# Diagonal blocks of 32 plain units in a graph attention kernel, and row counts by VectorE

## The chip, the cores and the metric

The kernel runs on one core of a Trainium2 chip. The metric is the device time of one execution in microseconds (us), as the median of several runs. The profile is of one further execution. Engines are named as the profile names them: PE (TensorE) for matmuls, PEld for its weight loads, DVE (VectorE), ACT (ScalarE), POOL (GpSimd) and SP, which issues transfers.

## The reference

`x` has 8192 nodes of 128 numbers, `adj` is an 8192 x 8192 matrix of zeros and ones with about eight ones in a row. What must be computed:

```python
h = jnp.maximum(_layernorm(x, axis=-1), 0.0)
deg = jnp.clip(adj.sum(axis=1), 1.0)
dis = deg ** (-0.5)
diffusion = (dis[:, None] * adj * dis[None, :]) @ h - h
norms = jnp.maximum(jnp.linalg.norm(h, axis=-1), COS_EPS)
sim = h @ h.T / (norms[:, None] * norms[None, :])
attn = softmax(beta * sim * adj, axis=1)
out = x + diffusion + sigmoid(alpha) * (attn @ h - h)
```

So there are two large parts: the attention sums, which need the cosine of every pair of nodes, an exponential, the mask of the adjacency and a product with h; and the diffusion sums, which need the row counts `deg` of the adjacency and a product with the scaled h.

## The kernel before, in words

The nodes are cut into 64 tiles of 128, and these into 8 panels of 8 tiles. The main loop makes the attention sums in steps, one **unit** a step. A unit is a pair (panel, s): the cosines of tile s with the 1024 nodes of the panel, in one step. There are two kinds.

- A **plain** unit: PE makes the cosines (`cosines`, 6 matmuls of 512 columns), ACT the exponentials (`exponential`), DVE applies the mask to 32-bit words (`own_mask` of the vector block, on L1006), ACT rounds the words to their 16-bit head (`own_head`, L740), POOL subtracts to get the 16-bit tail (`own_tail`, L581), and PE multiplies head and tail with h (`own_sums`, 24 matmuls, L1255 to L1258).
- A **mirrored** unit serves the pair of tiles in both directions. ACT and DVE make unmasked words in halves (L733, L747, L995), POOL masks them for the panel's own sums (`own_mask`, L575), PE also turns them with 8 transposes (`turn_word`, L1189), DVE masks the turned words (`back_mask`, L1022), and PE makes 24 more matmuls for the sums of tile s (`back_sums`, L1276 to L1278), which DVE adds to their place (L1032).

Every engine runs its own list in program order. The list `UNITS` sets the order of steps. Tiles come in four groups of 16 (two panels each). For a pair of groups (g, f) with f below g there is a block of 32 mirrored units; for each group there is a diagonal block (g, g), of 24 units before: 8 plain, 8 mirrored, 8 plain. Blocks run in the order (0,0), (1,0), (1,1), (2,0), (2,1), (2,2), (3,0), (3,1), (3,2), (3,3). In step n PE makes the cosines of unit n, the back sums of unit n-2 and the own sums that `SUMS_AT` puts there: those of n-2 among mirrored units, of n-3 among plain ones. The lists of the other engines are written in the same steps; POOL's tail of unit n-2 must be done before DVE masks unit n, since they share buffers.

The adjacency comes in 32 chunks (a panel by 16 tiles, cast to 8-bit floats on the way), loaded by POOL's queue into three places (`load_rows`, L504, four transfers a chunk, at steps in `LOADS`). DVE transposes each chunk in four quarters (`turn`, L960, at steps in `TURNS`), and SP stores the quarters for the second half of the kernel. The ones in each of a chunk's 32 rows of 512 bytes are counted too: either ACT sums rows (`ROWS_A`), or POOL adds four rows onto themselves twice (`halve_rows`, L592 and L593) and DVE sums the bytes that are left (`sum_bytes`, L966; at steps in `SUMS_H`). A one has the byte 56.

The layer norm of panels 0 and 1 is done before the loop, that of the others inside it, spread over steps after a start in `LATE` by the offsets in `PLACES`; `QUARTERS` are the steps in which PE turns four tiles of their unit vectors. After the loop come the diffusion sums, 4096 matmuls on L1320.

Of the kernel before, what the change touches and what calls it, by code (L numbers as in the profile page):

```python
# [14 lines left out]
def gnn_block_kernel(nc, x, adj, alpha, beta, out):  # L15
# [21 lines left out]
    PT = 8  # L37
# [14 lines left out]
    for g in range(CH):  # L52
# [5 lines left out]
        UNITS += [(2 * g, s) for s in range(16 * g, 16 * g + 8)]  # L58
        UNITS += [(2 * g + 1, s) for s in range(16 * g, 16 * g + 16)]
    END = len(UNITS)  # L60

    def mirrored(n):
        return 0 <= n < END and UNITS[n][1] // PT < UNITS[n][0]
# [15 lines left out]
    for n in range(END):  # L79
        SUMS_AT.setdefault(n + (2 if mirrored(n) or mirrored(n + 1) else 3), []).append(n)  # L80
# [13 lines left out]
    ROWS_A = {}  # L94

# [9 lines left out]
    def plan_sums(k, whole, halved):  # L105
# [3 lines left out]
        for part, pos in enumerate(halved):  # L109
            SUMS_H[pos] = (k, (4 if whole else 0) + part)  # L110

    for base, g, f, first, second in BLOCKS:
# [15 lines left out]
        else:  # L128
            ORDER += [(2 * g, g), (2 * g + 1, g)]
            plan_turns(base, k, [(-1, 0, 0, "F"), (1, 0, 1, "F"), (3, 0, 2, "M"), (5, 0, 3, "M"), (7, 1, 0, "F"), (9, 1, 1, "F"),  # L130
                                 (13, 1, 2, "F"), (17, 1, 3, "F")])
            if g == 0:
                plan_loads(2, [1, 2, 3, 4])
            plan_loads(k + 3, [base + 12, base + 13, base + 14, base + 15])
            if g == 0:
                plan_loads(k + 4, [base + 23, base + 24, base + 25, base + 26])
                plan_sums(k, (), range(base + 4, base + 12))
                plan_sums(k + 1, (), [*range(base + 12, base + 16), base + 16, base + 18, base + 20, base + 22])
            else:
                plan_loads(k + 4, [base + 16, base + 17, base + 18, base + 19])  # L140
                plan_sums(k, range(base - 8, base), range(base - 4, base))
                plan_sums(k + 1, (), range(base + 8, base + 16))
# [49 lines left out]
    def stores_before(i):  # L192
# [27 lines left out]
    with ctx:  # L220
# [56 lines left out]
        rows_turn = [kb4(4 * s, 4).bitcast(u32).rearrange("p (a h r v) -> p h v a r", h=2, r=32, v=2) for s in range(RS)]  # L277
# [1081 lines left out]
```

## Time and profile before

| what | value |
|---|---|
| time, median of 3 runs | 1827.91 us (1827.75 to 1829.83) |
| time of the profiled execution | 1829.32 us, span 1826.9 us |
| busy over the span | PE 96%, PEld 82%, DVE 66%, ACT 53%, POOL 62% |
| the chain that ended last | PE 78%, POOL 4%, DVE 3%, ACT 2% |
| main loop | from 26.31 us to about 1369 us |

A share of busy time is a mean over stages with different limits. PE records overlap (a matmul of 128 columns is recorded as 0.22 us and the next starts 0.056 us later), so PE's times are read from starts. Matmuls on L1226 are the first cosines of a unit that follows a plain one, those on L1222 of a unit that follows a mirrored one, so the start of each first cosine marks a step.

### The profile page before, as it was taken

How to read it: one execution, taken by the hardware profiler on the slowest of the kernel's cores; microseconds unless marked ns; L12 is line 12 of the kernel's file. 1: busy time of each engine (PE TensorE's matmuls, PEld its weight loads, DVE VectorE, ACT ScalarE, POOL GpSimd, SP SyncE). 2: the span in 40 equal slices, each digit the busy share in tenths (PEclk: the TensorE clock that was granted, in tenths of full speed). 3: DMA queues.
4: the chain of work that ended last, by engine and by line, in shares of the span. 5: the costliest groups of instructions: out<-in, count | busy, mean ns of one | idle time of the engine just before them, and what ended most of it. 6: DMA issues, size and time to landing. Idle time of an engine off the chain costs nothing.

```text
span 1826.9 us, 48090 instructions
## 1 busy us (share of the span) xinstructions
PE 1756.5 (96%) x20042; PEld 1489.9 (82%) x20042; DVE 1203.3 (66%) x1777; ACT 965.3 (53%) x1481; POOL 1140.4 (62%) x1118
## 2 busy tenths in 40 slices
PE   6889999999999999999999999999999999999999
PEld 4667788778888888778888888888778888888888
DVE  5668877778888887778888878887769511011111
ACT  6659678677667678677666666658663000000000
POOL 8889898777899898778888788787760400000000
PEclk9999999999999999999999999999999999999999
DMA  9978899294988798495997797885247554455530
GB/s 136 168 124 140 122 127 112 66 144 112 142 98 138 126 141 96 69 141 120 137 102 128 116 132 109 148 118 77 87 170 275 174 205 159 168 182 205 174 105 13
DMA packets 177946, 242.18 MB, mean 133 GB/s; under 512 B 24004, under 2 KB 147140, under 8 KB 173636
## 3 DMA queue, kind: packets, MB, share of 16 engines
q0 software_dynamic: 141440, 67.12, 46.6%
q1 hardware_dynamic: 30148, 158.87, 23.2%
q10 hardware_dynamic: 6144, 13.11, 2.6%
q8 instruction: 161, 2.64, 0.6%
q14 instruction: 53, 0.43, 0.1%
HBM read 364.90 MB, written 75.50 MB: 241 GB/s over the span
## 4 chain that ended last, share of the span: by engine, by line
PE 78%; POOL 4%; DVE 3%; ACT 2%; issue 1%; DVEq 0%; POOLq 0%; ACTq 0%
PE banks L1320 22%; PE banks L1189 10%; PE banks L1255 5%; PE banks L1258 5%; PE banks L1257 5%; PE banks L1276 5%; PE banks L1278 5%; PE banks L1277 5%; PE banks L1224 5%; PE banks L1223 5%; PE banks L1222 5%; POOL arena L581 2%; DVE counts L1127 2%; ACT arena L740 1%; ACT arena L747 1%
## 5 line engine op out<-in xcount | busy, mean ns | idle before, releaser
L575 POOL TENSOR_TENSOR arena<-arena 128x1024 f32<-128x1024 f32 x224 | 530.5, 2368 | 158.4 <-DVE arena L995 157.6
L733 ACT ACTIVATE banks<-banks,consts 128x512 f32<-128x512 f32 (+1 forms) x512 | 406.7, 794 | 342.2 <-PE banks L1224 299.3
L995 DVE SCALAR_TENSOR_TENSOR arena<-banks,consts,arena 128x512 f16<-128x512 f32 x448 | 358.9, 801 | 106.2 <-ACT arena L747 106.0
L1255 PE MATMUL banks<-h,arena 128*128 128x129 f16 x2304 | 407.4, 221 | 9.3 <-POOL arena L581 7.6
L1258 PE MATMUL banks<-h,arena 128*128 128x129 f16 x2304 | 406.8, 221 | 0.0
L1257 PE MATMUL banks<-hlo,arena 128*128 128x128 f16 x2304 | 406.7, 220 | 0.0
L747 ACT ACTIVATE arena<-banks,consts 128x512 f16<-128x512 f32 x448 | 379.1, 846 | 15.9 <-POOL arena L575 1.2
L1022 DVE TENSOR_TENSOR arena<-banks,arena 128x1024 f32<-128x1024 f32 x224 | 271.2, 1211 | 100.3 <-issue 94.7
L1276 PE MATMUL banks<-h,arena 128*128 128x129 f16 x1792 | 317.5, 222 | 3.1 <-issue 2.7
L1278 PE MATMUL banks<-h,arena 128*128 128x129 f16 x1792 | 317.4, 219 | 0.0
L1277 PE MATMUL banks<-hlo,arena 128*128 128x128 f16 x1792 | 317.3, 218 | 0.0
L1189 PE MATMUL banks<-ident,arena 128*128 128x128 f32 x1792 | 272.6, 275 | 23.9 <-DVE arena L995 23.9
L1189 PEld LDWEIGHTS banks<-ident,arena 128*128 128x128 f32 x1792 | 206.2, 141 | 73.8 <-DVE arena L995 33.8
L1152 DVE SCALAR_TENSOR_TENSOR arena<-banks,ends,arena 128x128 f32<-128x128 f32 x128 | 38.9, 347 | 319.7 <-PE banks L1320 318.5
L1255 PEld LDWEIGHTS banks<-h,arena 128*128 128x128 f16 x2304 | 226.6, 98 | 23.8 <-POOL arena L581 16.0
L1257 PEld LDWEIGHTS banks<-hlo,arena 128*128 128x128 f16 x2304 | 226.7, 98 | 5.1 <-issue 1.7
L1320 PE MATMUL banks<-uT_hi,arena 128*128 128x256 f16 x2048 | 224.9, 273 | 2.6 <-DVE uT_hi L1124 2.6
L1258 PEld LDWEIGHTS banks<-h,arena 128*128 128x128 f16 x2304 | 226.6, 98 | 0.0
L1320 PE MATMUL banks<-uT_lo,arena 128*128 128x256 f16 x2048 | 225.0, 273 | 0.0
L1320 PEld LDWEIGHTS banks<-uT_hi,arena 128*128 128x128 fp8e4 x2048 | 200.3, 98 | 25.9 <-issue 2.8
L1320 PEld LDWEIGHTS banks<-uT_lo,arena 128*128 128x128 fp8e4 x2048 | 200.4, 98 | 23.2
L1276 PEld LDWEIGHTS banks<-h,arena 128*128 128x128 f16 x1792 | 174.4, 97 | 30.6 <-issue 3.7
(148 smaller groups left out, 2733.8 us busy)
## 6 DMA issues: line engine op xcount, KB each, us to landing
at_scratch<-arena SPq DMA_DIRECT2D x128, 512.0 KB, 5.5
arena<-at_scratch SPq DMA_DIRECT2D x32, 2048.0 KB, 8.9
arena<-adj_in_dram POOLq DMA_DIRECT2D x120, 512.0 KB, 13.0
arena<-at_scratch SPq DMA_DIRECT2D x24, 512.0 KB, 9.5
arena<-adj_in_dram POOLq DMA_DIRECT2D x16, 256.0 KB, 20.0
h_scratch<-asb SPq DMA_DIRECT2D x8, 512.0 KB, 9.0
arena<-h_scratch SPq DMA_DIRECT2D x8, 512.0 KB, 6.2
arena<-h_scratch ACTq DMA_DIRECT2D x8, 512.0 KB, 3.8
```

What stands on the lines that cost most here:

```text
L575: nc.gpsimd.tensor_tensor(own_words[n % 3], words[n % 2], at8[F_OF[n] % 2][:, :, UNITS[n][1] % B], ALU.mult).then_inc(own_masked, 1)
L733: nc.scalar.activation(cos_at[SLOT[n]][:, of, :], cos_at[SLOT[n]][:, of, :], ACT.Exp, bias=ebias[:, 0:1], scale=ab[:, 1:2]).then_inc(exp_d ...
L747: nc.scalar.activation(halves16(words[n % 2])[:, HALF * half:HALF * (half + 1), 1], cos_at[SLOT[n]][:, half, :], ACT.Identity, bias=cneg). ...
L995: nc.vector.scalar_tensor_tensor(out=w[:, :, 0], in0=cos_at[SLOT[n]][:, half, :], scalar=cneg, in1=w[:, :, 1], op0=ALU.add, op1=ALU.subtra ...
L1189: return nc.tensor.transpose(turned[:, t // 4, P * (t % 4):P * (t % 4 + 1)], words[n % 2][:, P * t:P * (t + 1)], ident32[:, :])
L1255: nc.tensor.matmul(acc_ps[:, bank, col:col + P + 1], head[:, of], h1[:, s, 0:P + 1], start=(first and t % 3 == 0), stop=False, skip_group_ ...
L1257: nc.tensor.matmul(acc_ps[:, bank, col:col + P], head[:, of], hlo[:, s, :], start=False, stop=False, skip_group_check=True)
L1258: last = nc.tensor.matmul(acc_ps[:, bank, col:col + P + 1], tail[:, of], h1[:, s, 0:P + 1], start=False, stop=final, skip_group_check=True)
L1276: nc.tensor.matmul(back_ps[:, 0:P + 1], w[:, of, 1], h1[:, source, 0:P + 1], start=(t == 0), stop=False, skip_group_check=True)
L1277: nc.tensor.matmul(back_ps[:, 0:P], w[:, of, 1], hlo[:, source, :], start=False, stop=False, skip_group_check=True)
L1278: last = nc.tensor.matmul(back_ps[:, 0:P + 1], w[:, of, 0], h1[:, source, 0:P + 1], start=False, stop=(t == PT - 1), skip_group_check=True)
L1320: return nc.tensor.matmul(tile_sums(panel, t), slot8[k % SL][:, 2 * (j // 8) + j % 8 // B, t * P:(t + 1) * P, j % B], y[s // 32][:, s % 32 ...
```

## The change

All diagonal blocks are made of 32 plain units (both panels with all 16 tiles of the group), so 32 mirrored units go and 64 plain ones come: 320 steps instead of 288, 192 mirrored and 128 plain. In five chunks (both of block (0,0), the second of each other diagonal block) the rows are no longer halved by POOL: a new function `sum_rows` lets DVE sum two rows of 512 bytes in one operation, 16 operations a chunk, at steps in the new list `ROWS_V`. Own sums of the last plain units before a mirrored one come a step earlier. The steps of transposes, loads and the late layer norm are new.

```diff
         BLOCKS.append((len(UNITS), g, g, 2 * g, 2 * g + 1))
-        UNITS += [(2 * g, s) for s in range(16 * g, 16 * g + 8)]
-        UNITS += [(2 * g + 1, s) for s in range(16 * g, 16 * g + 16)]
+        UNITS += [(panel, s) for panel in (2 * g, 2 * g + 1) for s in range(16 * g, 16 * (g + 1))]
...
     def mirrored(n):
-        return 0 <= n < END and UNITS[n][1] // PT < UNITS[n][0]
+        return 0 <= n < END and UNITS[n][1] // 16 < UNITS[n][0] // 2
...
-        SUMS_AT.setdefault(n + (2 if mirrored(n) or mirrored(n + 1) else 3), []).append(n)
+        SUMS_AT.setdefault(n + (2 if mirrored(n) or mirrored(n + 1) or mirrored(n + 2) else 3), []).append(n)
...
+    def plan_rows(k, places):
+
+        for i, pos in enumerate(places):
+            ROWS_V.setdefault(pos, []).append((k, 2 * i))
...
             ORDER += [(2 * g, g), (2 * g + 1, g)]
-            plan_turns(base, k, [(-1, 0, 0, "F"), (1, 0, 1, "F"), (3, 0, 2, "M"), (5, 0, 3, "M"), (7, 1, 0, "F"), (9, 1, 1, "F"),
-                                 (13, 1, 2, "F"), (17, 1, 3, "F")])
+            plan_turns(base, k, [(-1, 0, 0, "F"), (1, 0, 1, "F"), (5, 0, 2, "F"), (9, 0, 3, "F"), (13, 1, 0, "F"), (17, 1, 1, "F"),
+                                 (21, 1, 2, "F"), (25, 1, 3, "F")])
             if g == 0:
                 plan_loads(2, [1, 2, 3, 4])
             plan_loads(k + 3, [base + 12, base + 13, base + 14, base + 15])
+            plan_loads(k + 4, [base + 28, base + 29, base + 30, base + 31])
             if g == 0:
-                plan_loads(k + 4, [base + 23, base + 24, base + 25, base + 26])
-                plan_sums(k, (), range(base + 4, base + 12))
-                plan_sums(k + 1, (), [*range(base + 12, base + 16), base + 16, base + 18, base + 20, base + 22])
+                plan_rows(k, [0, 1, 2, 3, 4, 4, 5, 6, 6, 7, 8, 8, 9, 10, 10, 11])
+                plan_rows(k + 1, range(12, 28))
             else:
-                plan_loads(k + 4, [base + 16, base + 17, base + 18, base + 19])
                 plan_sums(k, range(base - 8, base), range(base - 4, base))
-                plan_sums(k + 1, (), range(base + 8, base + 16))
+                plan_rows(k + 1, [base + pos for pos in (0, 2, 3, 4, 6, 7, 8, 10, 11, 12, 14, 15, 16, 18, 19, 20)])
...
-    LATE = {3: 3, 2: 14, 4: 30, 5: 37, 7: 100, 6: 122}
+    LATE = {3: 0, 2: 22, 4: 42, 5: 49, 7: 112, 6: 134}
...
+            def sum_rows(k, row):
+                panel, cc = ORDER[k]
+                dve.wait_ge(rows_loaded[k % RS], 16 * Q * (k // RS + 1))
+                with nc.allow_low_precision(reason="whole numbers up to 512 times 56"):
+                    nc.vector.tensor_reduce(out=row_counts[:, panel, row:row + 2, cc], in_=rows_bytes[k % RS][:, row:row + 2, :],
+                                            axis=AX.X, op=ALU.add).then_inc(rows_summed, 1)
...
                 if n in TURN_AT:
                     turn(TURN_AT[n])
+                for k, row in ROWS_V.get(n, ()):
+                    sum_rows(k, row)
```

Those who wait for counted rows (the loads into a freed place, the reload of h, the sum over all rows) now wait for the new semaphore `rows_summed` as well. The offsets in `PLACES` for panels 3 and 2 are spread wider, and `QUARTERS` moves with them.

What this does to DVE's list at the start of block (0,0), before (L1006 is the mask of a plain unit, L960 a transpose of a chunk's quarter, L932 statistics of panel 3, L966 the sum of halved rows):

```order
L1006 SCALAR_TENSOR_TENSOR arena<-banks,consts,arena 128x1024 x2
L960 STREAM_TRANSPOSE arena<-arena 128x1024
L1006 SCALAR_TENSOR_TENSOR arena<-banks,consts,arena 128x1024 x2
L960 STREAM_TRANSPOSE arena<-arena 128x1024
L932 BN_STATS stats<-asb 128x6 x4
L1006 SCALAR_TENSOR_TENSOR arena<-banks,consts,arena 128x1024 x2
L960 STREAM_TRANSPOSE arena<-arena 128x1024
```

And now (L1027 is the mask, L974 the transpose, L946 the statistics, L991 the new sum of two rows):

```order
L1027 SCALAR_TENSOR_TENSOR arena<-banks,consts,arena 128x1024
L991 TENSOR_REDUCE counts<-arena 128x2
L946 BN_STATS stats<-asb 128x6 x4
L1027 SCALAR_TENSOR_TENSOR arena<-banks,consts,arena 128x1024
L974 STREAM_TRANSPOSE arena<-arena 128x1024
L991 TENSOR_REDUCE counts<-arena 128x2
L1027 SCALAR_TENSOR_TENSOR arena<-banks,consts,arena 128x1024
L991 TENSOR_REDUCE counts<-arena 128x2
L1027 SCALAR_TENSOR_TENSOR arena<-banks,consts,arena 128x1024
L991 TENSOR_REDUCE counts<-arena 128x2
```

A sum of rows stands behind nearly every mask, the first one behind the mask of unit 0, and the statistics of panel 3 stand three steps earlier.

POOL's list through the middle and the end of block (1,1), before (L575 masks a mirrored unit, L504 loads a quarter of a chunk, L592 and L593 halve rows, L581 is the tail of a plain unit):

```order
L575 TENSOR_TENSOR arena<-arena 128x1024
L504 DMA arena<-adj_in_dram 32x32x512
L592 TENSOR_TENSOR half_sums<-arena 128x256
L593 TENSOR_TENSOR half_sums<-half_sums 128x4x32
L581 TENSOR_TENSOR arena<-arena 128x1024
L504 DMA arena<-adj_in_dram 32x32x512
L581 TENSOR_TENSOR arena<-arena 128x1024
L504 DMA arena<-adj_in_dram 32x32x512
L581 TENSOR_TENSOR arena<-arena 128x1024
L504 DMA arena<-adj_in_dram 32x32x512
```

And now, at the end of that block (L595 is the tail of a plain unit, L518 the load, L589 the mask of a mirrored unit):

```order
L518 DMA arena<-adj_in_dram 32x32x512
L595 TENSOR_TENSOR arena<-arena 128x1024 x13
L518 DMA arena<-adj_in_dram 32x32x512
L595 TENSOR_TENSOR arena<-arena 128x1024
L518 DMA arena<-adj_in_dram 32x32x512
L595 TENSOR_TENSOR arena<-arena 128x1024
L518 DMA arena<-adj_in_dram 32x32x512
L595 TENSOR_TENSOR arena<-arena 128x1024
L518 DMA arena<-adj_in_dram 32x32x512
L589 TENSOR_TENSOR arena<-arena 128x1024
```

The halving is gone from the block. One chunk's four loads, which stood beside mirrored units, now stand behind the tails of units 12 to 15 of the block; the other chunk's, which stood behind the first four of the last eight plain units, now stand behind the last four.

## Rows read from the trace of the kernel before

**Rows 1.** Busy time by stage, for five blocks: (0,0), (1,0), (1,1), (2,2), (3,3).

```profile
core 0: us, PE busy (x) PEld busy (x) DVE busy (x) ACT busy (x) POOL busy (x), PEclk, DMA share, GB/s
26.31:135.09 108.78, 87.44 (x912) 63.46 (x913) 69.93 (x98) 66.41 (x90) 91.25 (x116) 0.94 1.06 150
135.09:302.92 167.83, 160.71 (x1964) 133.95 (x1965) 136.34 (x214) 138.38 (x250) 150.78 (x192) 0.99 0.86 122
302.92:394.06 91.14, 87.90 (x1023) 68.77 (x1020) 65.14 (x76) 61.93 (x78) 71.94 (x54) 0.98 0.74 102
...
708.68:799.94 91.26, 87.97 (x1022) 68.84 (x1020) 66.19 (x79) 59.12 (x69) 69.34 (x50) 0.98 0.72 99
...
1271.54:1369.00 97.46, 90.84 (x1077) 71.81 (x1075) 66.47 (x90) 62.74 (x80) 65.56 (x43) 0.98 0.36 133
```

**Rows 2.** PE in order of time, plain units of (1,1), then mirrored ones of (2,1).

```profile
321.76 0.38 PE L1226 MATMUL banks<-uT_hi 128*128 128x512 f16 x1
...
324.41 0.38 PE L1226 MATMUL banks<-uT_hi 128*128 128x512 f16 x1
...
639.73 0.61 PE L1189 MATMUL banks<-ident,arena 128*128 128x128 f32 x4
640.17 0.38 PE L1222 MATMUL banks<-uT_hi 128*128 128x512 f16 x1
...
645.06 0.38 PE L1222 MATMUL banks<-uT_hi 128*128 128x512 f16 x1
```

**Rows 3.** PE in order of time, from plain to mirrored: inside (1,1), then at its end.

```profile
327.06 0.38 PE L1226 MATMUL banks<-uT_hi 128*128 128x512 f16 x1
...
332.60 0.63 PE L1189 MATMUL banks<-ident,arena 128*128 128x128 f32 x4 [2.73 <-DVE arena L995]
...
339.63 0.38 PE L1222 MATMUL banks<-uT_hi 128*128 128x512 f16 x1
...
394.06 0.38 PE L1226 MATMUL banks<-uT_hi 128*128 128x512 f16 x1
...
405.29 0.38 PE L1222 MATMUL banks<-uT_hi 128*128 128x512 f16 x1
```

**Rows 4.** POOL in order of time, the last two tails before that first place.

```profile
328.13 4.24 POOL L581 TENSOR_TENSOR arena<-arena 128x1024 f16<-128x1024 f32 x2 [0.52 <-ACT arena L740]
```

**Rows 5.** DVE in order of time, masks and a transpose among plain units of (1,1).

```profile
322.16 1.28 DVE L1006 SCALAR_TENSOR_TENSOR arena<-banks,consts,arena 128x1024 f32<-128x1024 f32 x1 [0.36 <-POOL arena L581]
323.36 1.24 DVE L960 STREAM_TRANSPOSE arena<-arena 128x1024 uint32<-128x1024 uint32 x1
325.11 1.28 DVE L1006 SCALAR_TENSOR_TENSOR arena<-banks,consts,arena 128x1024 f32<-128x1024 f32 x1 [0.51 <-POOL arena L581]
```

**Rows 6.** Groups by line: the two reductions along a row that DVE does.

```profile
L966 DVE TENSOR_REDUCE counts<-half_sums 128x4 uint16<-128x512 uint8 x232 | 156.5, 674 | 0.8 <-POOL half_sums L593 0.8
...
L1108 DVE TENSOR_REDUCE arena<-counts 128x256 f32<-128x1024 uint16 x1 | 1.2, 1207 | 0.0
```

**Rows 7.** POOL in order of time, tails with loads between them, block (1,1).

```profile
384.06 2.29 POOL L581 TENSOR_TENSOR arena<-arena 128x1024 f16<-128x1024 f32 x1
386.16 1.11 POOL L504 DMA_DIRECT2D arena<-adj_in_dram  x1
386.97 2.45 POOL L581 TENSOR_TENSOR arena<-arena 128x1024 f16<-128x1024 f32 x1
```

**Rows 8.** Busy time in block (0,0) of halving (DVE's part first), of tails, of masks.

```profile
26.31:142.00 115.69, 10.40 (x16) 20.35 (x32) 0.93 1.01 146
...
26.31:142.00 115.69, 35.69 (x16) 0.93 1.01 146
...
26.31:142.00 115.69, 18.89 (x8) 0.93 1.01 146
```

**Rows 9.** POOL's waits from 26 to 140 us: total, times, longest.

```profile
POOL arena L581 <- ACT arena L740: 9.3, 6, 3.4
POOL arena L575 <- DVE arena L995: 4.9, 5, 2.3
```

**Rows 10.** Transfers issued from 12 to 13.3 us, the last of chunk 0: landing time.

```profile
arena<-adj_in_dram POOLq DMA_DIRECT2D x2, 256.0 KB, 21.5
```

More of the change, by code:

```diff
@@ L94, in gnn_block_kernel @@
     ROWS_A = {}
+    ROWS_V = {}
     def plan_turns(base, k, places):
@@ L152, in rows_to, with pairs_to @@
         return sum(2 for kk, _ in ROWS_A.values() if kk <= k)
+    def pairs_to(k):
+        return sum(1 for ops in ROWS_V.values() for kk, _ in ops if kk <= k)
     def halves_to(k):
@@ L194, in stores_before @@
         return sum(1 for m in range(i) if SLOTS_OF_AT[m] == SLOTS_OF_AT[i])
-    LATE = {3: 3, 2: 14, 4: 30, 5: 37, 7: 100, 6: 122}
+    LATE = {3: 0, 2: 22, 4: 42, 5: 49, 7: 112, 6: 134}
     RANK = {p: i for i, p in enumerate([0, 1] + list(LATE))}
-    PLACES = {p: (4, 5, 5, 6, 7, 10, 11, 12, 13, 14) if p == 3 else (4, 6, 6, 8, 9, 12, 13, 15, 15, 17) for p in LATE}
-    QUARTERS = {20: (3, 0), 22: (3, 1), 34: (2, 0), 36: (2, 1), 58: (4, 0), 60: (4, 1), 74: (5, 0), 76: (5, 1),
-                146: (7, 0), 148: (7, 1), 162: (6, 0), 164: (6, 1)}
+    PLACES = {p: {3: (4, 7, 7, 11, 12, 16, 17, 20, 20, 24), 2: (4, 7, 7, 9, 10, 13, 14, 16, 16, 18)}.get(p, (4, 6, 6, 8, 9, 12, 13, 15, 15, 17))
+              for p in LATE}
+    QUARTERS = {27: (3, 0), 29: (3, 1), 43: (2, 0), 45: (2, 1), 67: (4, 0), 69: (4, 1), 75: (5, 0), 77: (5, 1),
+                163: (7, 0), 165: (7, 1), 171: (6, 0), 173: (6, 1)}
     QUARTER_COUNT = {pq: i + 1 for i, pq in enumerate(QUARTERS[e] for e in sorted(QUARTERS))}
@@ L277, in gnn_block_kernel @@
         rows_turn = [kb4(4 * s, 4).bitcast(u32).rearrange("p (a h r v) -> p h v a r", h=2, r=32, v=2) for s in range(RS)]
+        rows_bytes = [kb4(4 * s, 4).bitcast(mybir.dt.uint8).rearrange("p (a l) -> p a l", l=HALF) for s in range(RS)]
         rows_words = [kb4(4 * s, 4).bitcast(u32).rearrange("p (r l) -> p r l", l=P) for s in range(RS)]
@@ L356, in gnn_block_kernel @@
         rows_counted = sem("rows_counted")
+        rows_summed = sem("rows_summed")
         merged = sem("merged")
@@ L455, in _ @@
                         sp.wait_ge(rows_counted, rows_to(k))
+                        sp.wait_ge(rows_summed, pairs_to(k))
                         sp.wait_ge(half_made, halves_to(k))
@@ L463, in _ @@
             sp.wait_ge(rows_counted, rows_to(CHUNKS))
+            sp.wait_ge(rows_summed, pairs_to(CHUNKS))
             sp.wait_ge(half_made, halves_to(CHUNKS))
@@ L499, in load_rows @@
                     pool.wait_ge(at_ready, turns_of(k - RS)[-1] + 1)
-                    pool.wait_ge(half_made, halves_to(k - RS))
+                    pool.wait_ge(rows_summed, pairs_to(k - RS))
+                    if halves_to(k - RS):
+                        pool.wait_ge(half_made, halves_to(k - RS))
                     if rows_to(k - RS):
@@ L1107, in _ @@
                     dve.wait_ge(merged, len(MERGES))
+                    dve.wait_ge(rows_summed, pairs_to(CHUNKS))
                     nc.vector.tensor_reduce(out=rowsums, in_=row_counts.rearrange("p m r k -> p (m r) k"), axis=AX.X,
```

## The prediction

> **What bounds the kernel now.** I read the busy time by stage first, block by block, then PE in order of time inside a few blocks, then the engines that PE waits for there. Among mirrored units PE is the bound: its first cosines come 4.89 us apart (640.17 to 645.06), and so they stand, step after step, through blocks (2,0) to (3,2). Among plain units it is too, at 2.65 us (321.76 to 324.41) [rows 2]. So time is lost where the kinds meet, and in the first blocks: (0,0) took 108.78 us, while 16 plain and 8 mirrored units are 81.5 us of PE's work at these rates; (1,1) and (2,2) took 91.1 and 91.3 for the same work, (3,3) with its end 97.5 [rows 1].
>
> The dearest meeting is a plain unit before a mirrored one. From 327.06 to 339.63 PE did a plain step (2.65), a mirrored one (4.89) and four more turns (0.44, 639.73 to 640.17) [rows 2]; that is 7.98 us of work in 12.57 us, so 4.6 us went, 2.73 of it in one wait for DVE's masks [rows 3]. The end of (1,1), 394.06 to 405.29, lost 3.25 us in the same way [rows 3]. Such a place stands twice in (0,0), (1,1) and (2,2) and once in (3,3): seven before, three after, since the diagonal blocks now hold no mirrored unit.
>
> **The change, part by part.**
>
> *PE's work.* 64 plain units come and 32 mirrored ones go: 64 x 2.65 - 32 x 4.89 = +13.1 us, 3.3 us a block [rows 2]. This is certain as long as plain steps hold 2.65 us. Taken alone, the change is a loss.
>
> *Meetings that go.* In (1,1), (2,2) and (3,3) the inner one goes: -4.6 us each [rows 3], -13.8 us.
>
> *Meetings that stay.* At the end of (1,1) and (2,2) own sums of one unit now come a step earlier, into PE's wait. Own sums are half of a plain step (24 matmuls of 128 columns beside 6 of 512), 1.3 us. Their tail is ready: the last two tails started at 328.13 and took 4.24, so the first was done at 330.2 [rows 4], and PE waited until 332.60 [rows 3]. They save 1.3 us. Against it, four loads now stand behind the last four tails. A tail with a load takes 386.97 - 384.06 = 2.91 us on POOL, a tail alone 2.10 (384.06 to 386.16) [rows 7], and 2.91 is 0.26 over PE's step. The end before had such loads a few units earlier. I take 0.4 us for their place: -0.9 us a block, -1.8 us. Bounds: -1.3 and +1.0 (four times 0.26).
>
> *Loads in the middle.* The other four loads stood beside mirrored units, where POOL has 4.89 us for a step; behind plain tails they cost 4 x 0.26 = 1.0 us a block if nothing absorbs it [rows 2, 7], and nothing if PE's extra turns of unit vectors there give POOL the time. I take 1.0: +2.0 us. Panel 5's last late steps on ACT also move into (1,1): +0.5 us.
>
> *Row sums on DVE.* The trace has no sum of two rows of 512 bytes. DVE's sum of 512 bytes is recorded at 674 ns, and a reduction of 1024 16-bit values at 1207 ns [rows 6]. The new operation reads 1024 bytes: 1.21 us recorded. Records overlap: behind the mask that starts at 322.16 and is recorded as 1.28 us, the transpose starts at 323.36 [rows 5], so a mask takes 1.20 us of DVE's time and the new sum 1.13. Below, nothing speaks for less than the 0.6 us of half the data; above, bytes could be slower than 16-bit values, but the 512 bytes of rows 6 show no sign of it. A plain step of DVE is then 1.20 + 1.13 = 2.33 us, or 1.20 + 1.16 with a transpose (its record of 1.24 less the same 0.08); the two never stand in one step outside block (0,0). It fits into PE's 2.65 us, into the time in which DVE waits for POOL today (0.36 and 0.51 us in rows 5, more where no transpose stands). So in (1,1), (2,2) and (3,3) the sums cost nothing; they would begin to cost at 1.45 us each.
>
> The Trainium skill, VectorE: DVE Perf Modes, section "The DRAIN you can't avoid", says that the next VectorE operation doesn't start until the pipe is empty. By that, block (0,0) would take about 5 us more than I say (the last rival). The trace disagrees: the transpose started 0.08 us before the record of the mask ended [rows 5].
>
> *Block (0,0).* Here POOL works hardest, 91.25 of 108.78 us [rows 1], and I follow it from its first tail to its last, which ends with the block. 16 more tails are +33.6 us at 2.10 [rows 7]; 8 masks of mirrored units go, -18.9, and 16 halvings, -20.4 [rows 8]; three more loads fall into the stretch, +2.4 [rows 7]. The late layer norm in it is the same (all of panel 3, the first parts of panel 2). Sum: -3.3 us. POOL's waits there were 9.3 + 4.9 = 14.2 us [rows 9]. Some go, because the late work is spread wider and no mirrored chain is left. One comes: the sum behind the mask of unit 0 needs all of chunk 0, whose last transfers, issued before 13.3 us, land 21.5 us later [rows 10], so about 34 us; until then DVE can't mask unit 1, and POOL is some 3 us without work. DVE, with 32 masks, 32 sums, ten transposes and about 6 us of the rest (92 us from 34 us on), is close behind POOL and will make it wait in steps with two sums (3.5 us). I take 12.3 us of waits, -1.9 us, and the block at -5.2 us. Bounds: waits of 6.5 us (the first two alone), -11 us; waits of 17.5 us, no gain.
>
> *Block (1,0).* It took 167.83 us for 32 x 4.89 = 156.5 us of units [rows 1, 2]; the rest is late work of panels 2, 4 and 5 on POOL. Their steps shift by some units against the loads, and panel 4's products and panel 5's roots now fall among four loads. The first meeting gains 1.3 us, the collision costs about as much: 0, from -3 to +4.
>
> *Sum.* 13.1 - 3.3 (the part of (0,0), which is in its own term) - 13.8 - 1.8 + 2.0 + 0.5 - 5.2 + 0 = -8.5 us. The profiled execution took 1829.3 us, 1.4 over the median, so it would be 1820.8 and the median **1819.4 us**. Mirrored blocks and the diffusion sums behind the loop stay as they are.
>
> **The rivals.**
>
> *It gains more.* If PE covers the last meetings and POOL's waits in (0,0) fall to the first two, 6 us more go there and 2 to 3 at the meetings: 1811 us. For it: wider spread of the late work. Against: DVE is nearly as full as POOL in (0,0).
>
> *It gains nothing.* If (0,0) ends where it did and the collisions in (1,0) cost their 4 us, 1819.4 + 5.2 + 4 = 1828.6 us. For it: +13.1 us are sure, and the gains are waits that can return.
>
> *VectorE becomes the bound of plain steps (slower).* If a sum takes 1.6 us, a step of DVE is 2.80 us: 48 steps of three blocks lose 0.15 us each, 7 us, and 32 sums of block (0,0) 0.47 each, 15 us: 1841 us. It decides from 1.45 us a sum. Against it: both rows of the reductions, and a mask that is released by POOL, not by DVE [rows 5, 6].
>
> *DVE's operations don't overlap.* If each ran for the whole of its record, a step of DVE would be 1.28 + 1.21 = 2.49 us, 0.16 over what I take; PE's step would still cover it in three blocks, and block (0,0) would lose 32 x 0.16 = 5 us, its whole gain: 1824.6 us. Rows 5 speak against it, with the transpose 0.08 us into the mask's record. It is what the section of the skill named above would have.
>
> **How the numbers follow.** A measurement of this kernel can tell about 0.2% (3.7 us) from no change. The forecast has 0.5, with a range of its own from 1813 to 1825; more gain 0.2; nothing 0.17; VectorE as the bound 0.10; no overlap 0.03. Below 1824.2 lie nearly all of the forecast and the gain: faster 0.69. Within 0.2%: the case of nothing and the edges, 0.19. Slower 0.12. The range must hold the first three cases but for their ends: 1807 to 1830 us.
>
> **What the profile would show.** First cosines of plain units 2.65 us apart through the middle of (1,1), (2,2) and (3,3), with the new sums at about 1.2 us recorded; 3.1 where PE also makes four turns of unit vectors. Three places with a wait of PE for DVE before turns, of 1.5 to 2.7 us, in place of seven. First cosines of block (1,0) at about 130 us, not 135.1. (1,1) near 90 us, (1,0) near 168. The prediction is wrong if plain steps come 2.8 us apart or more, if DVE waits long for chunk 0 or another chunk's landing, or if POOL's late work holds PE in (1,0) by more than before.

## The result and the profile after

The changed kernel took 1832.10 us, median of 14 runs (1829.47 to 1833.78), against 1828.45 us of the kernel before on the same chip (14 runs, 1827.33 to 1829.83): a ratio of 1.0020, 95% interval 1.0012 to 1.0029. It is slower by 3.65 us where 8.5 us less had been forecast. The profiled execution took 1833.78 us, its span is 1832.0 us: 5.0 us over the profiled span of before, and it is with this difference that the accounts below are made.

Busy time by stage, for the blocks (0,0), (1,0), (1,1), (2,2) and (3,3) of the changed kernel, each from its first cosine to that of the next block (the last one to the end of the last cosine). It answers to [rows 1], whose last row reached 7.8 us further:

```profile
core 0: us, PE busy (x) PEld busy (x) DVE busy (x) ACT busy (x) POOL busy (x), PEclk, DMA share, GB/s
26.38:129.53 103.15, 89.97 (x897) 60.10 (x897) 91.69 (x99) 76.39 (x89) 87.09 (x85) 0.94 1.11 157
129.53:303.78 174.25, 161.84 (x1966) 135.17 (x1965) 135.58 (x212) 138.00 (x246) 149.00 (x188) 0.98 0.85 120
303.78:394.21 90.43, 89.60 (x1006) 65.10 (x1004) 74.98 (x69) 72.97 (x83) 77.02 (x55) 1.00 0.61 94
709.16:803.13 93.97, 90.61 (x1006) 66.16 (x1004) 75.54 (x71) 69.24 (x69) 72.00 (x39) 0.98 0.57 91
1274.98:1366.26 91.28, 88.28 (x971) 63.69 (x969) 73.98 (x78) 66.16 (x64) 65.71 (x33) 0.98 0.33 122
```

Set beside the same stretches of before, with the prediction's terms added up by block:

| block | before | after | difference | forecast |
|---|---|---|---|---|
| (0,0) | 108.78 | 103.15 | -5.6 | -5.2 |
| (1,0) | 167.83 | 174.25 | +6.4 | 0 |
| (1,1) | 91.14 | 90.43 | -0.7 | 3.3 - 4.6 - 0.9 + 1.0 + 0.5 = -0.7 |
| (2,2) | 91.26 | 93.97 | +2.7 | 3.3 - 4.6 - 0.9 + 1.0 = -1.2 |
| (3,3) to the last cosine | 89.69 | 91.28 | +1.6 | 3.3 - 4.6 = -1.3 |

The mirrored blocks behind (1,1) and the stretch behind the loop differ by 0.6 us in all. So (1,1) is in sum as forecast, and 13 of the 13.5 us missed lie in three places: (2,2), (3,3), and (1,0).

In block (1,1) the steps are as they were to be. PE's first cosines of plain units (two a unit, one for each half of 512 columns), which answer to [rows 2]:

```profile
351.21 0.38 PE L1250 MATMUL banks<-uT_hi 128*128 128x512 f16 x1
...
353.86 0.38 PE L1250 MATMUL banks<-uT_hi 128*128 128x512 f16 x1
...
356.51 0.38 PE L1250 MATMUL banks<-uT_hi 128*128 128x512 f16 x1
```

They come 2.65 us apart. DVE in the same stretch (answers to [rows 5]; L1027 is the mask, L991 the new sum), and below it the group of all new sums from the groups by line (answers to [rows 6]):

```profile
351.90 1.28 DVE L1027 SCALAR_TENSOR_TENSOR arena<-banks,consts,arena 128x1024 f32<-128x1024 f32 x1 [0.40 <-POOL arena L595]
353.10 1.21 DVE L991 TENSOR_REDUCE counts<-arena 128x2 uint16<-128x1024 uint8 x1
354.94 1.28 DVE L1027 SCALAR_TENSOR_TENSOR arena<-banks,consts,arena 128x1024 f32<-128x1024 f32 x1 [0.63 <-POOL arena L595]
```

```profile
L991 DVE TENSOR_REDUCE counts<-arena 128x2 uint16<-128x1024 uint8 x80 | 96.3, 1208 | 2.7 <-DMA arena<-adj_in_dram 2.7
```

The sum is recorded at 1208 ns, as estimated, DVE waits for POOL behind it, and one wait for chunk 0 of 2.7 us (about 3 us without work for POOL had been worked out from it) is all that the sums wait for.

**Block (2,2).** PE's waits in it: what waited, for what, total, times, longest. In the kernel before the same block had one wait of 2.7 us for the masks on L995, at its inner meeting.

```profile
engine line waited for: us in total, times, longest us
PE banks L1279 <- DVE asb L1008: 3.3, 1, 3.3
```

L1008 is `add_acc`, which adds the finished own sums of a panel to their place, so that PE may begin those of the next panel. DVE, in order of time, around it (L974 is a transpose of a chunk's quarter):

```profile
763.43 1.24 DVE L974 STREAM_TRANSPOSE arena<-arena 128x1024 uint32<-128x1024 uint32 x1
765.30 1.28 DVE L1027 SCALAR_TENSOR_TENSOR arena<-banks,consts,arena 128x1024 f32<-128x1024 f32 x1 [0.64 <-POOL arena L595]
766.50 1.21 DVE L991 TENSOR_REDUCE counts<-arena 128x2 uint16<-128x1024 uint8 x1
767.63 1.35 DVE L1008 TENSOR_TENSOR asb<-banks,asb 128x387 f32<-128x387 f32 x3
```

And PE there: the last product of the old panel, the first product of the new one, and a cosine behind it.

```profile
763.46 0.22 PE L1282 MATMUL banks<-h,arena 128*128 128x129 f16 x1
...
768.33 0.22 PE L1279 MATMUL banks<-h,arena 128*128 128x129 f16 x1 [3.29 <-DVE asb L1008]
...
769.74 0.63 PE L1250 MATMUL banks<-uT_hi 128*128 128x512 f16 x1
```

The old panel's sums are complete just after 763.5 us, but the addition stands in DVE's list behind the mask of a later unit, which itself waits for POOL, and behind a row sum: it starts at 767.63, and PE gets on at 768.33. Then a second loss: the cosines take 0.63 us instead of 0.38. The granted clock of these stretches (columns as in the first fence, PEclk third from the end):

```profile
768.30:769.60 1.30, 1.27 (x23) 1.30 (x24) 1.30 (x3) 0.00 (x0) 1.30 (x1) 1.00 1.14 235
769.74:773.00 3.26, 3.26 (x15) 1.61 (x14) 1.56 (x2) 0.45 (x1) 0.20 (x1) 0.50 1.19 164
774.00:779.30 5.30, 5.30 (x64) 3.88 (x62) 4.49 (x4) 4.00 (x5) 3.71 (x2) 1.00 1.03 85
```

The clock stays at its upper level of 2.4 GHz for 1.3 us behind the wait, is at 1.2 GHz for 3.3 us, and is back: some 1.6 us of work lost. The two steps took 6.17 and 4.26 us where 5.3 would do for both; (3,3) has the same pair with 5.19 and 4.21, behind a wait of 2.3 us. Together that is 9.2 us.

The inner meetings of the kernel before had lost their time in the same two parts. Behind the wait for the masks stood a stretch at 1.2 GHz, in (1,1), (2,2) and (3,3) (columns as above):

```profile
333.20:336.50 3.30, 3.30 (x13) 1.69 (x11) 1.86 (x2) 1.60 (x2) 2.45 (x2) 0.50 0.00 0
739.40:742.70 3.30, 3.27 (x16) 2.03 (x15) 2.02 (x3) 2.08 (x3) 2.91 (x2) 0.50 0.02 5
1302.60:1305.90 3.30, 3.30 (x22) 2.40 (x21) 1.93 (x2) 2.51 (x4) 3.17 (x3) 0.50 0.00 0
```

So the 4.6 us of a meeting were a wait of 2.7 us and a fallen clock, and in (2,2) and (3,3) another wait, with a fallen clock behind it, took their place: 5.1 and 4.1 us.

**Block (1,0).** PE's waits around its beginning, before and after:

```profile
PE banks L1226 <- DVE uT_lo L1068: 4.5, 1, 4.5
PE banks L1189 <- DVE arena L995: 1.1, 2, 0.9
```

```profile
PE banks L1279 <- POOL arena L595: 4.0, 1, 4.0
PE banks L1213 <- DVE arena L1016: 0.6, 1, 0.6
```

Before, PE stood 4.5 us ahead of the block's first cosine, for panel 3's unit vectors. After, that cosine is early, but right behind it PE stands 4.0 us for a tail of POOL: the first cosine had moved across the loss, and the loss was still there. POOL's last tail of block (0,0), before and after, comes only 2.6 us earlier:

```profile
139.73 2.13 POOL L581 TENSOR_TENSOR arena<-arena 128x1024 f16<-128x1024 f32 x1
```

```profile
134.18 2.12 POOL L595 TENSOR_TENSOR arena<-arena 128x1024 f16<-128x1024 f32 x1
...
137.12 2.26 POOL L595 TENSOR_TENSOR arena<-arena 128x1024 f16<-128x1024 f32 x1
```

PE's wait of 4.0 us is for the tail before the last, which is done at 136.3. Part of the first step of (1,0) is clock as well: the granted clock is 0.50 from 134.8 to 141.5 us, in the kernel before from 135.2 to 138.5.

First cosines a few units on, after and then before, show how the gain of 5.6 us shrinks:

```profile
165.99 0.38 PE L1246 MATMUL banks<-uT_hi 128*128 128x512 f16 x1
...
219.74 0.38 PE L1246 MATMUL banks<-uT_hi 128*128 128x512 f16 x1
...
303.78 0.38 PE L1246 MATMUL banks<-uT_hi 128*128 128x512 f16 x1
```

```profile
167.53 0.38 PE L1222 MATMUL banks<-uT_hi 128*128 128x512 f16 x1
...
220.84 0.38 PE L1222 MATMUL banks<-uT_hi 128*128 128x512 f16 x1
```

At the seventh unit of (1,0) it is 1.5 us (167.53 and 165.99), at the seventeenth 1.1 (220.84 and 219.74). The second half of the block then takes 82.1 us before (to 302.92) and 84.0 after (to 303.78).

### The profile page after: what moved, and what is told of

Read it like the earlier page. It is cut to its first block, busy times and chain, and to the rows that moved or that the text cites. A ratio compares the mean times of both kernels' runs of the same rounds, so it can differ in the third digit from the quotient of the medians.

```text
span 1832.0 us, 47776 instructions
## 1 busy us (share of the span) xinstructions
PE 1770.6 (97%) x19978; PEld 1478.9 (81%) x19978; DVE 1253.3 (68%) x1753; ACT 1006.2 (55%) x1481; POOL 1155.0 (63%) x1070
## 4 chain that ended last, share of the span: by engine, by line
PE 74%; POOL 6%; DVE 4%; issue 3%; ACT 2%; DVEq 0%; POOLq 0%; ACTq 0%
PE banks L1344 22%; PE banks L1213 8%; PE banks L1279 5%; PE banks L1282 5%; PE banks L1281 5%; PE banks L1300 4%; PE banks L1302 4%; PE banks L1301 4%; PE banks L1248 4%; PE banks L1247 4%; PE banks L1246 4%; POOL arena L595 3%; DVE counts L1151 2%; PE banks L1250 1%; PE banks L1252 1%
## 5 line engine op out<-in xcount | busy, mean ns | idle before, releaser
L747 ACT ACTIVATE banks<-banks,consts 128x512 f32<-128x512 f32 (+1 forms) x512 | 434.6, 849 | 324.3 <-PE banks L1248 251.5
L589 POOL TENSOR_TENSOR arena<-arena 128x1024 f32<-128x1024 f32 x192 | 456.3, 2377 | 129.0 <-DVE arena L1016 128.4
L1279 PE MATMUL banks<-h,arena 128*128 128x129 f16 x2560 | 452.3, 221 | 20.9 <-POOL arena L595 13.8
L1016 DVE SCALAR_TENSOR_TENSOR arena<-banks,consts,arena 128x512 f16<-128x512 f32 x384 | 307.7, 801 | 86.8 <-ACT arena L761 86.7
L761 ACT ACTIVATE arena<-banks,consts 128x512 f16<-128x512 f32 x384 | 325.2, 847 | 13.2 <-POOL arena L589 0.7
L595 POOL TENSOR_TENSOR arena<-arena 128x1024 f16<-128x1024 f32 x128 | 278.7, 2189 | 73.7 <-ACT arena L754 73.5
L1279 PEld LDWEIGHTS banks<-h,arena 128*128 128x128 f16 x2560 | 251.4, 98 | 43.1 <-POOL arena L595 23.6
L1043 DVE TENSOR_TENSOR arena<-banks,arena 128x1024 f32<-128x1024 f32 x192 | 232.2, 1209 | 78.9 <-issue 76.8
L1281 PEld LDWEIGHTS banks<-hlo,arena 128*128 128x128 f16 x2560 | 251.5, 98 | 12.6 <-issue 0.8
L1282 PEld LDWEIGHTS banks<-h,arena 128*128 128x128 f16 x2560 | 251.5, 98 | 0.0
L1213 PE MATMUL banks<-ident,arena 128*128 128x128 f32 x1536 | 233.0, 274 | 6.4 <-DVE arena L1016 6.1
L1213 PEld LDWEIGHTS banks<-ident,arena 128*128 128x128 f32 x1536 | 176.4, 141 | 49.4 <-DVE arena L1016 15.0
```

The costliest lines, as they stand in the source:

```text
L589: nc.gpsimd.tensor_tensor(own_words[n % 3], words[n % 2], at8[F_OF[n] % 2][:, :, UNITS[n][1] % B], ALU.mult).then_inc(own_masked, 1)
L595: nc.gpsimd.tensor_tensor(own_planes[n % 3][:, 1, :], words[n % 2], own_planes[n % 3][:, 0, :], ALU.subtract).then_inc(own_masked, 1)
L747: nc.scalar.activation(cos_at[SLOT[n]][:, of, :], cos_at[SLOT[n]][:, of, :], ACT.Exp, bias=ebias[:, 0:1], scale=ab[:, 1:2]).then_inc(exp_d ...
L761: nc.scalar.activation(halves16(words[n % 2])[:, HALF * half:HALF * (half + 1), 1], cos_at[SLOT[n]][:, half, :], ACT.Identity, bias=cneg). ...
L1213: return nc.tensor.transpose(turned[:, t // 4, P * (t % 4):P * (t % 4 + 1)], words[n % 2][:, P * t:P * (t + 1)], ident32[:, :])
L1279: nc.tensor.matmul(acc_ps[:, bank, col:col + P + 1], head[:, of], h1[:, s, 0:P + 1], start=(first and t % 3 == 0), stop=False, skip_group_ ...
```

## The experiments

Every kernel here is the changed kernel with the edit shown. Each group of runs was measured beside runs of the kernel before on the same chip, and differences are taken to that median; the changed kernel stands at +3.65. The intervals reach 1.6 to 2.9 us to each side, so a difference to the changed kernel of less than about 2.3 us (two intervals of 1.6) is not clear of noise.

| edit | median, us | to before, us | ratio, 95% interval | to the changed kernel, us |
|---|---|---|---|---|
| addition one unit earlier | 1825.69 | -3.30 | 0.9971 to 0.9989 | -7.0 |
| three row sums later | 1829.94 | +0.95 | 0.9991 to 1.0009 | -2.7 |
| panel 2's roots earlier | 1832.03 | +3.04 | 1.0007 to 1.0024 | -0.6 |
| panels 4 and 5 earlier | 1829.98 | +0.99 | 0.9996 to 1.0013 | -2.7 |
| addition, and panels 4 and 5 | 1823.22 | -5.21 | 0.9956 to 0.9979 | -8.9 |
| panel 2's roots later | 1838.52 | +10.09 | 1.0043 to 1.0068 | +6.4 |
| loads of (0,0) later | 1831.31 | +2.88 | 1.0006 to 1.0023 | -0.8 |
| row sums of 16 bytes a row | 1825.90 | -2.53 | 0.9980 to 0.9997 | -6.2 |
| addition, panels 4 and 5, loads | 1820.72 | -8.35 | 0.9940 to 0.9965 | -12.0 |
| own sums late again | 1834.96 | +5.89 | 1.0021 to 1.0038 | +2.2 |
| row sums twice | 1894.39 | +65.32 | 1.0336 to 1.0368 | +61.7 |

**The addition earlier.**

```diff
-                    if last in SUMS_AT.get(n - 1, ()):
+                    if last in SUMS_AT.get(n if not mirrored(last) and not mirrored(last + 1) else n - 1, ()):
```

> Among plain units VectorE adds the finished own sums of a panel one unit earlier in its list, ahead of one mask and one row sum; nothing else moves. Theory A (TensorE's own sums of the first unit of the new panel wait for that addition, which stands too late in VectorE's list): the two long steps in block (2,2), 6.17 and 4.26 us in the changed kernel, and those in (3,3), 5.19 and 4.21 us, fall to 2.65 to 3.1 us each, which gives back 7 to 9 us: about 1823 to 1825 us. Rival B (VectorE is late there for its row sums or GpSimd for its loads, and the addition only stands behind them): the steps stay over 4 us and the total changes by less than 2 us.

7.0 us came back, theory A. PE's waits in block (2,2) of this kernel (columns as above):

```profile
PE banks L1250 <- DVE arena L1027: 0.4, 1, 0.4
PE banks L1279 <- POOL arena L595: 0.2, 1, 0.2
```

The wait for L1008 is gone, and with it the stretch at half clock: the pairs of steps take 3.58 and 2.66 us in (2,2), 2.97 and 2.66 in (3,3), 8.0 us less in all. The addition now stands ahead of the mask, still behind the transpose; it runs while PE makes cosines.

**The row sums around it later.**

```diff
-                plan_rows(k + 1, [base + pos for pos in (0, 2, 3, 4, 6, 7, 8, 10, 11, 12, 14, 15, 16, 18, 19, 20)])
+                plan_rows(k + 1, [base + pos for pos in (0, 2, 3, 4, 6, 7, 8, 10, 11, 12, 14, 15, 16, 22, 23, 24)])
```

> The three row sums at units 18, 19 and 20 of a diagonal block behind the first are moved to units 22, 23 and 24, so that none stands near the addition of the own sums of the panel; the addition stays in its place. Theory A (the place of the addition is the cause): only the row sum directly ahead of the addition, 1.13 us, comes out of TensorE's wait, in two blocks, and perhaps part of the half-clock stretch behind it: 2 to 4 us faster than the changed kernel. Rival B (the row sums are the cause): nearly all of the 9 us that the two places lose comes back, 1823 to 1825 us.

2.7 us, theory A. One row sum less stands ahead of the addition, and the wait in (2,2) falls by just that much:

```profile
PE banks L1279 <- DVE asb L1008: 2.2, 1, 2.2
```

No half clock followed it in this profile, so the profiled loop is 5.5 us shorter; that the clock held can't be put down to the edit, since with the own sums late (the last run below) it also held behind the full 3.3 us. Behind the loop a wait of PE for DVE grew from 1.2 to 2.8 us; its cause stays open.

**Panel 2's roots earlier, later, and the loads.** Three edits at the beginning of (1,0); each stands alone.

```diff
-... 2: (4, 7, 7, 9, 10, 13, 14, 16, 16, 18)
+... 2: (4, 6, 6, 9, 10, 13, 14, 16, 16, 18)
...
-... 2: (4, 7, 7, 9, 10, 13, 14, 16, 16, 18)
+... 2: (4, 7, 9, 10, 11, 14, 15, 16, 16, 18)
...
-            plan_loads(k + 4, [base + 28, base + 29, base + 30, base + 31])
+            plan_loads(k + 4, [base + pos + 3 * (g == 0) for pos in (28, 29, 30, 31)])
```

> One step of panel 2's late work on GpSimd (the roots that ScalarE's next step waits for) is issued one unit earlier, at the end of block (0,0). Theory A (the first long step of block (1,0), 10.24 us where the units before and behind take 4.89, is ScalarE waiting 3.7 us for these roots behind GpSimd's loads): that step falls to 6 to 7.5 us, block (1,0) takes 170 to 172 us instead of 174.25, the total is 2.5 to 4 us shorter. Rival B (the work in front of the roots is late anyway, so that GpSimd reaches them no sooner, or block (0,0) ends later by as much): the time stays within 1 us of the changed kernel.

Theory A fell: ScalarE's wait for the roots shrank from 3.73 to 0.81 us, and the step took 10.40 us as before. The roots were done 3.2 us sooner, and the tail that now stood behind them, not ahead, came 2.7 us later; PE still waited 3.3 us for tails.

> The roots of panel 2's late layer norm (10 operations on GpSimd, 3.05 us) move from unit 29 to unit 31, behind the last plain tail of block (0,0), and ScalarE's step that needs them one unit later. Issuing them one unit earlier had left the long first step of block (1,0) as it was (10.40 us). Theory A (GpSimd itself is behind there: plain tails with loads take 2.9 us for each 2.65 us of TensorE, and the roots are pushed in front of tails that TensorE waits for): the step falls to 7 to 8 us, a part returns at the next steps, and the total is 1.5 to 3 us shorter than the changed kernel. Rival B (it is ScalarE's chain, not GpSimd's backlog, that makes the step long): no gain, or a loss of 1 to 2 us where ScalarE now waits at the first mirrored unit.

This came out worse than either theory. The step fell to 6.42 us, so GpSimd's queue does set it; but ScalarE then waited 4.35 us for the roots, in front of the exponentials of the next unit, whose step took 9.98 us, and two later steps 7.48 and 6.77. The 3 us of roots are paid in GpSimd's queue when they stand ahead of the tails, and in ScalarE's when they stand behind them.

> The four loads behind the last four plain tails of block (0,0) are issued at units 31 to 34, the place relative to the block's end where they stood in the kernel before; other blocks keep theirs. Theory A (GpSimd is behind at the end of the first block): three loads of 0.85 us leave the stretch ahead of the first mirrored unit, the long step of 10.24 us falls by 2 to 2.6 us and the total by 1.5 to 2.5 us. Rival B (the loads are covered there, and what is long is the chain from the last plain unit to the first mirrored one): within 0.5 us. Rival C (the rows then land too late for their turns at unit 38): the gain is given back there.

The step fell to 8.50 us, and PE's wait for the tail from 4.0 to 2.7 us:

```profile
PE banks L1279 <- POOL arena L595: 2.7, 1, 2.7
PE banks L1213 <- DVE arena L1016: 1.4, 4, 0.6
```

In the profiled loop that is 1.3 us (1364.62 against 1365.88 for the start of the last cosine); the medians, 0.8 us apart, lie within their uncertainty. The step fell by 1.7 us, a little under theory A's 2 to 2.6, and the loop by 1.3 where A had 1.5 to 2.5 in all. So the trace speaks for theory A at a smaller size, and the medians decide nothing: the loads that the prediction priced in (1,1) and (2,2) cost something where POOL was behind already, in (0,0).

**Panels 4 and 5 at their old places.**

```diff
-    LATE = {3: 0, 2: 22, 4: 42, 5: 49, 7: 112, 6: 134}
+    LATE = {3: 0, 2: 22, 4: 38, 5: 45, 7: 112, 6: 134}
```

> The late layer norms of panels 4 and 5 start four units earlier, at the places in block (1,0) where they stood in the kernel before, relative to that block's first unit. Theory A (steps 58 to 63 of the changed kernel lose 5.7 us, against 3.8 in the kernel before, because products and roots of these panels now fall among four loads): about 2 us come back, in block (1,0). Rival B (the loss of (1,0) has only to do with its first steps and with panel 2): no change beyond 0.5 us, or a loss where panel 4 now starts nearer to panel 2.

2.7 us, theory A. The second half of (1,0) takes 82.14 us (219.35 to 301.49), as in the kernel before:

```profile
219.35 0.38 PE L1246 MATMUL banks<-uT_hi 128*128 128x512 f16 x1
...
301.49 0.38 PE L1246 MATMUL banks<-uT_hi 128*128 128x512 f16 x1
```

(1,1) also gained 1.1 us. The pairs in (2,2) and (3,3) took 10.20 and 9.25 us, 0.2 less than in the changed kernel: their loss is another.

**Both, and all three.** The edits are those shown above.

> The earlier addition of own sums and the places of panels 4 and 5 of the kernel before, together. Theory A (the two losses are apart from each other in place and cause): the gains add, 6.4 + 2.1 = 8.5 us under the changed kernel, about 1823.6 us and 5 us under the kernel before. Rival B (block (2,2) takes part of the gain of block (1,0) back, as it did when the late work was moved alone, where the two long steps there grew to 7.30 and 2.90 us): 1825 us or more.

> The earlier addition, panels 4 and 5 at their old places, and the four loads of block (0,0) at units 31 to 34. Alone these three gave 6.4, 2.1 and 0.8 us against the changed kernel; the first two together gave 8.9. Theory A (three separate places): about 1822.4 us, 6 us under the kernel before; the first step of block (1,0) is 8.5 us instead of 9.9. Rival B (the loads' gain is taken back in block (1,0), where panel 4 now starts earlier): 1823 us or more.

Theory A in both: -8.9 and -12.0 us to the changed kernel, the second 8.35 us under the kernel before (about 6 had been expected; in the trace the loads took 1.4 us off the start of (1,1), 300.49 against 301.90). The blocks of that kernel, in the view of the first fence:

```profile
core 0: us, PE busy (x) PEld busy (x) DVE busy (x) ACT busy (x) POOL busy (x), PEclk, DMA share, GB/s
26.32:129.38 103.06, 89.61 (x896) 59.81 (x897) 91.70 (x99) 76.26 (x89) 86.64 (x84) 0.95 1.11 157
129.38:300.49 171.11, 160.64 (x1965) 133.99 (x1965) 136.39 (x213) 139.05 (x251) 152.26 (x201) 0.99 0.85 120
300.49:389.80 89.31, 89.05 (x1007) 65.42 (x1004) 74.29 (x68) 71.85 (x78) 74.71 (x43) 1.00 0.65 100
704.79:794.60 89.81, 89.13 (x1007) 65.42 (x1005) 75.42 (x71) 69.25 (x69) 72.04 (x39) 1.00 0.60 95
```

In (1,1) and (2,2) PE is recorded as busy in all but 0.3 and 0.7 us, at full clock.

**The row sums, made short and doubled.** The kernel with short sums leaves 31 of 32 bytes of a row out of the counts of five chunks.

```diff
-... in_=rows_bytes[k % RS][:, row:row + 2, :],
+... in_=rows_bytes[k % RS][:, row:row + 2, 0:16],
...
+                    i = next(twice)
+                    nc.vector.tensor_reduce(out=all_h[:, i:i + 1].bitcast(mybir.dt.uint16), in_=rows_bytes[k % RS][:, row:row + 2, :],
+                                            axis=AX.X, op=ALU.add)
                     nc.vector.tensor_reduce(out=row_counts[:, panel, row:row + 2, cc],
```

> Each of the new row sums reads 2 x 16 bytes instead of 2 x 512, with the same waits and signals, so that VectorE has only about 0.1 to 0.2 us of it; the row degrees leave out the rest of each row. Theory A (the sums are hidden, as the prediction had it, apart from the one that stands ahead of the addition of own sums): plain steps stay at 2.65 us; the two places in blocks (2,2) and (3,3) lose 2 to 3 us less in all; block (0,0) ends 0 to 3 us earlier; 1827 to 1830 us. Rival B (VectorE is what holds block (0,0), and the sums are the cost of the change): 5 us or more come back in (0,0), below 1825 us.

1825.9 us, 6.2 less: between the two, with A's account. (0,0) ended 3.2 us earlier, (1,1) took 90.42 us as with whole sums, and the pairs of steps in (2,2) and (3,3) took 1.0 and 2.7 us less. So in the blocks behind the first the sums cost nothing, except ahead of the addition.

> Each new row sum is done twice, the second copy to an unused place, so that a sum costs 2.26 us of VectorE instead of 1.13. Theory A (as the prediction has it, VectorE has slack among plain units and the sums are hidden): four plain steps of blocks (1,1) to (3,3) hold four masks, three sums and a transpose, 4 x 1.20 + 3 x 1.13 + 1.16 = 9.35 us of 10.6; doubled they are 12.74, which is 2.1 us over, some 11 us a block, 34 us for three; block (0,0), where sums shortened to a few elements gave back 3.2 us, gets up to 36 us more on VectorE and ends 20 to 36 us later: 1885 to 1905 us. Rival B (VectorE is already the bound of these steps, with its waits only apparent): each of the 80 sums adds its whole 1.13 us, 90 us, 1922 us. Rival C (it has far more slack than these rows say): under 1860 us.

1894.4 us, theory A, as worked out from masks of 1.20, sums of 1.13 and transposes of 1.16 us. DVE then runs without a gap:

```profile
379.74 1.27 DVE L1032 SCALAR_TENSOR_TENSOR arena<-banks,consts,arena 128x1024 f32<-128x1024 f32 x1
380.93 1.21 DVE L994 TENSOR_REDUCE all_h<-arena 128x2 uint16<-128x1024 uint8 x1
382.06 1.21 DVE L996 TENSOR_REDUCE counts<-arena 128x2 uint16<-128x1024 uint8 x1
383.18 1.27 DVE L1032 SCALAR_TENSOR_TENSOR arena<-banks,consts,arena 128x1024 f32<-128x1024 f32 x1
```

A step with a doubled sum is 3.44 us from mask to mask; (1,1) and (2,2) got 9.6 and 9.2 us longer (11 forecast), (3,3) 12.7, (0,0) 30.5: 62 us.

**Own sums late again.**

```diff
-        SUMS_AT.setdefault(n + (2 if mirrored(n) or mirrored(n + 1) or mirrored(n + 2) else 3), []).append(n)
+        SUMS_AT.setdefault(n + (2 if mirrored(n) or mirrored(n + 1) else 3), []).append(n)
```

> One edit of the change is undone: the own sums of the last plain unit but one before a mirrored unit again come three units behind their cosines, not two, at the ends of blocks (0,0), (1,1) and (2,2). Theory A (the prediction: they fill TensorE's wait, 1.3 us each): 3.9 us slower than the changed kernel, about 1836 us, with the two or three steps around each block's end 1.3 us longer. Rival B (TensorE waits there for the same thing either way, and the sums only change places with the wait): within 1 us of the changed kernel.

2.2 us slower by the medians, between the two theories and not clear of noise. The profile speaks for B where the clock holds: the first three steps of (2,0) took 16.57 us against 16.39, those of (1,0) 21.49 against 20.88. Those of (3,0) took 17.87 against 16.37, but there the granted clock was 0.50 from 807.8 to 811.1 us. So the place of the own sums is worth 0.2 us in (2,0), not 1.3; the sums mostly change places with the wait: at the end of (1,1) PE waits 3.3 us for DVE here, and 1.3 for the tail and 1.1 for DVE in the changed kernel. The profiled execution of this run took 1831.69 us, 2.1 less than that of the changed kernel: behind the waits of 3.3 us in (2,2) and 2.3 us in (3,3) the clock did not fall, and the second steps of the pairs took 2.65 us. In (2,2), with the columns of the first fence:

```profile
768.10:773.50 5.40, 5.40 (x63) 3.98 (x64) 4.26 (x6) 2.15 (x2) 1.94 (x2) 1.00 1.18 177
```

Over the runs of this kernel the mean granted clock was 0.990 to 0.993, against 0.991 to 0.995 of the changed kernel, so the medians hold clock as well as the edit; in what shares is not shown.

## Why the prediction was wrong, point by point

- *PE's work, +13.1 us*: right. Plain steps held 2.65 us.
- *Meetings that go, -4.6 us each*: this step failed, in (2,2) and (3,3). The inner meeting was also the place where the own sums passed from one panel to the next. That passage stayed and now stands among plain units: the addition on DVE came late in its list, PE waited 3.3 us in (2,2) and 2.3 us in (3,3), and in both blocks the clock fell behind the wait, as it had behind the meetings that went. 9.2 us were lost in the profile, and moving the addition alone gave 7.0 us back by the medians; the rest of both blocks was 2.4 us better than forecast. In (1,1), where ACT copies the panel's sums and DVE adds none, the term held. The prediction listed masks, loads and sums of the plain steps but not what happens once in a block, when the panel changes.
- *Row sums on DVE, 1.13 us, costing nothing in three blocks*: right in duration (1.21 us recorded) and, between panel changes, in price; the doubled sums bear out the slack too. But a sum ahead of the addition lies on PE's path and cost its 1.1 us, as the run with three sums moved shows. In the doubled run sum follows sum after 1.13 and mask follows sum after 1.12 us (380.93, 382.06, 383.18), where a record is 1.21 us: records overlap by 0.08 us here too. The section of the Trainium skill that the last rival drew on, VectorE: DVE Perf Modes, "The DRAIN you can't avoid", adds that an operation that isn't held starts earlier, and these rows agree with that.
- *Block (0,0), -5.2 us*: the number came out (-5.6) by luck, its reason did not. It was followed on POOL to its last tail, but the wait that ended the block before was PE's for panel 3's unit vectors, 4.5 us; with that gone the first cosine moved ahead, while POOL's last tail of the block starts at 137.1 us instead of 139.7, 2.6 us earlier, and PE waited 4.0 us behind the cosine for the tail before that one. By the seventh unit of (1,0) the gain is 1.5 us. So about 3.7 us of this term were never gained.
- *Block (1,0), 0 from -3 to +4*: it took 6.4 us more, outside these bounds. Beside those 3.7 us, the late work of panels 4 and 5 among the loads cost 2.0 us in its second half; with their places restored it took the old time. That the roots hold POOL's and ACT's lists at its beginning is shown by the two runs that moved them; what place would cost nothing was not found.
- *Meetings that stay, loads in the middle, panel 5*: together they hold in (1,1), -0.7 us forecast and measured, but singly they do not, so that is luck in part. The tail of the own sums that come a step earlier was not ready, though [rows 4] had been read so; at the end of (1,1) and of (2,2) PE waited for it:

```profile
PE banks L1279 <- POOL arena L595: 1.3, 1, 1.3
```

The first three steps behind the end of (1,1) took 16.39 us, against 16.12 before; what was gained came ahead of it, in the last two plain steps (2.65 us each, 3.07 and 3.16 before). The loads in the middle cost nothing instead of 1.0 us: the steps of units 12 to 17 took 2.65 us, or 3.09 with turns of unit vectors. Panel 5 cost 1.1 us instead of 0.5: units 3 to 9 took 20.9 us in (1,1) and 19.7 in (2,2), and 19.7 in (1,1) with panels 4 and 5 earlier.
- *VectorE as the bound of plain steps*: this rival was rightly held unlikely. The rival *It gains nothing* had part of the miss: the gain of (0,0) that returns, and late work in (1,0). The other part, a single operation in the wrong place of its list, stood in no rival.

The total was missed by 12 us by the medians: some 7 us in the panel changes, the rest, by the trace, at the beginning and in the second half of (1,0). With the three edits the same change is 8.35 us faster than the kernel before, close to what was forecast for it, though in part by other terms; but these are edits that the change did not have.

## What to carry to other kernels

When units of one kind are lined up, list not only what each step does but what happens once, at the change of a panel or a buffer, and see where it stood: a wait that covered it may be the very one that is removed. Measure a stage's gain some steps behind its end too, since the first operation of the next stage can move across a wait that stays. An operation that another engine waits for belongs ahead of work in its engine's list that nobody waits for.

## What the hardware showed that was not expected

A wait of 3.3 us in PE cost more than itself: 1.3 us after its end the granted clock was at its lower level for 3.3 us. A wait of 2.3 us in (3,3) was followed by a slow step too (4.21 us for 2.65), one of 2.2 us in (2,2), in the run with three row sums moved, was not (2.65), and with the own sums late the same waits of 3.3 and 2.3 us were not either. In the kernel before, the clock fell behind the wait of 2.7 us at the inner meetings of (1,1), (2,2) and (3,3) and held, at 1.00 from 394.06 to 405.29 us, behind one of 2.70 at the end of (1,1). So the same wait can cost the clock or not; what decides it is not shown here. The new sum of bytes takes 1208 ns for 1024 elements and 175 ns for 32, so 1.04 ns an element: (1208 - 175) / 992. The Trainium skill, VectorE: DVE Perf Modes, section "The perf-mode tier table", has this operation at its plain rate for 16-bit and 32-bit floats alike. The trace agrees as far as it goes: a sum of 1024 bytes took 1208 ns, one of 1024 16-bit values 1207 in [rows 6].
